# Two graph layers on eight cores: the last relu and addition on other engines, fewer leading transposes, new places for all jobs

**Profile.** The page is one execution under the profiler, slowest core; times in us unless marked ns, Lnnn a source line. Parts: engine busy times, 40 slices in busy tenths (PEclk is TensorE's granted clock), DMA queues, the critical chain, the costliest instruction groups (busy, mean ns, idle before and its releaser), DMA issues.

```text
span 195.3 us, 4005 instructions; the slowest of 8 cores (194.4 to 195.3 us)
## 1 busy us (share of the span) xinstructions
PE 185.2 (95%) x1330; PEld 149.7 (77%) x1330; DVE 163.6 (84%) x535; ACT 132.7 (68%) x291; POOL 84.0 (43%) x97
## 2 busy tenths in 40 slices
PE   7999999999999999999999999999999999999830
PEld 7876779767677778687968787676879999989820
DVE  0539999999999998789999999998673889896893
ACT  3589999778968999494789648998623150672522
POOL 1235966263226227433463424699500300566323
PEclk9999999999999999999999999999999999999995
DMA  4998992000000000000003000000000000000033
GB/s 147 251 328 242 142 316 85 3 0 0 3 2 0 3 0 0 2 7 0 0 3 107 0 2 3 0 0 3 0 0 3 2 0 3 0 2 0 3 107 107
DMA packets 8422, 9.17 MB, mean 47 GB/s; under 512 B 1361, under 2 KB 7122, under 8 KB 8402
## 3 DMA queue, kind: packets, MB, share of 16 engines
q1 hardware_dynamic: 8402, 8.92, 16.2%
HBM read 7.87 MB, written 1.05 MB: 46 GB/s over the span
## 4 chain that ended last, share of the span: by engine, by line
PE 93%; DVE 5%; POOL 1%; issue 1%; POOLq 0%
PE turned_bank L838 15%; PE out_bank L861 14%; PE job_bank L828 13%; PE job_bank L620 12%; PE job_bank L622 11%; PE job_bank L621 11%; PE turned_bank L628 4%; PE job_bank L688 1%; PE job_bank L690 1%; PE job_bank L689 1%; PE job_bank L743 1%; DVE adjacent L1289 1%; PE turned_bank L861 1%; DVE stats L1292 1%; DVE adjacent L1283 1%; PE turned_bank L620 1%
## 5 line engine op out<-in xcount | busy, mean ns | idle before, releaser
L1353 POOL TENSOR_TENSOR probs<-probs,row_inv 128x512 f32<-128x512 f32 x32 | 34.1, 1067 | 42.2 <-DVE row_inv L1142 42.2
L1049 ACT ACTIVATE probs<-probs,exp_bias 128x512 f32<-128x512 f32 x64 | 45.7, 715 | 3.0 <-DVE exp_bias L1133 3.0
L1133 DVE CUSTOM_DVE_ANT_0 probs<-job_bank,column_bias,row_neg_scale 128x512 f32<-128x512 f32 x64 | 46.5, 746 | 0.4 <-issue 0.4
L1151 DVE TENSOR_TENSOR turned<-turned_bank,edge_sent 128x512 f32<-128x512 f32 x64 | 41.9, 680 | 3.1 <-PE turned_bank L838 2.8
L838 PE MATMUL turned_bank<-ident,probs 128*128 128x128 f32 x256 | 34.5, 276 | 0.0
L838 PEld LDWEIGHTS turned_bank<-ident,probs 128*128 128x128 f32 x256 | 28.8, 141 | 7.0 <-issue 5.2
L1057 ACT ACTIVATE probs<-probs,row_inv 128x512 f32<-128x512 f32 x32 | 23.0, 718 | 8.9 <-DVE row_inv L1142 8.8
L861 PE MATMUL out_bank<-turned,value 128*64 128x256 f32 x192 | 22.9, 384 | 0.0
L1334 POOL TENSOR_TENSOR rstd<-var,neg_half 128x1 f32<-128x1 f32 (+1 forms) x12 | 7.9, 656 | 29.2 <-DVE var L1162 29.2
L861 PEld LDWEIGHTS out_bank<-turned,value 128*64 128x64 f32 x192 | 12.9, 136 | 7.7 <-issue 2.3
L530 POOL TENSOR_TENSOR edge<-edge,adjacent 128x512 f32<-128x512 f32 x8 | 10.7, 1346 | 17.1 <-ACT edge L1009 17.1
(11 more groups left out here) (208 smaller groups left out, 471.5 us busy)
## 6 DMA issues: line engine op xcount, KB each, us to landing
adjacent<-in_adj_t_dram SPq DMA_DIRECT2D x4, 512.0 KB, 9.5
x_turned<-in_x_t_dram SPq DMA_DIRECT2D x4, 256.0 KB, 6.5
adjacent<-in_W_qk_dram SPq DMA_DIRECT2D x4, 256.0 KB, 5.7
mix<-in_x_dram SPq DMA_DIRECT2D x2, 512.0 KB, 7.6
edge<-in_W_v_dram SPq DMA_DIRECT2D x1, 512.0 KB, 9.3
hop<-in_L_gnn_W_out_dram SPq DMA_DIRECT2D x1, 512.0 KB, 10.7
out_dram<-y SPq DMA_DIRECT2D x1, 512.0 KB, 3.0
out_dram<-adjacent SPq DMA_DIRECT2D x4, 128.0 KB, 1.7
```

The source lines that it names most:

```text
L1049: nc.scalar.activation(half, half, ACT.Exp, bias=exp_bias[:, u % STATS:u % STATS + 1], scale=-1.0, accum_out=row_sum[:, i:i + 1]).then_inc ...
L1133: nc.vector.tensor_tensor_reduce(out=unit_probs(s, u), in0=bank[plan.bank["score", u]][:, :], in1=column_bias[:, :], scale=row_neg_scale[: ...
L1151: nc.vector.tensor_tensor(turned[:, u % 2, :, i * P:(i + 1) * P], turned_bank[u % 2][:, :].rearrange("p (j i) -> p j i", j=NT), receivers( ...
L1353: nc.gpsimd.tensor_tensor(half, half, row_inv[:, i:i + 1].broadcast_to([P, N]), ALU.mult).then_inc(probs_written[u % NT].sem, 1)
```

**Old kernel.**

| | before |
|---|---|
| time, median of 3 (lowest to highest) | 197.58 us (197.49 to 198.01) |
| the profiled execution's own time | 196.99 us |
| its span, slowest core (all cores) | 195.3 us (194.4 to 195.3) |
| PE busy | 185.2 us (95%) |
| DVE / ACT / POOL busy | 163.6 (84%) / 132.7 (68%) / 84.0 us (43%) |
| chain that ended last | PE 93%, DVE 5%, POOL 1%, issue 1% |
| granted TensorE clock, mean over cores | 0.984 to 0.988 |

**Reference program.**

```python
# layer 0, x (512, 256), per head
attn = softmax(q @ k.T * 64 ** -0.5) * 0.33 + 0.33 * adj + 0.33 * exp(-adj)
x = layernorm(x + concat(attn @ v) @ W_out + b_out)
# layer 1
Xw = x @ Wv + bv
e = leaky_relu(Xw @ aw[:d] + (Xw @ aw[d:])[:, None] + ab, 0.2)
t = adj * exp(e);  t = t / (t.sum(-1) + 1e-12)
H = x @ Wk[0] + (t @ x) @ Wk[1] + (t @ t @ x) @ Wk[2] + bk.sum(0)
x = layernorm(x + relu(H))
```

**Patch.** Six things differ. (1) For row tiles 0, 1 and 2 of the last graph, the relu runs on ScalarE and the addition of the residual on GpSimd; before, one VectorE instruction did both. Tile 3 keeps it. Statistics are a job of their own, with its own place. (2) The last tile is normalised as (y - mean) * rstd in one VectorE instruction that no longer needs the shift, and moments write the variance ahead of the negated mean, each with a semaphore. (3) GpSimd makes the low halves of the hop weights (setup_hop0, setup_hop12) and, in step FIRST, of the next graph's x (x_split). (4) 32 leading transposes in place of 40. (5) All places of all lists are new. (6) Semaphore counts follow. edge_mask stays on VectorE. Of the lists of places, the diff shows those of the start and the end of the last.

```diff
--- before.py
+++ after.py
 BEFORE_JOBS = [
-    (14.392, "mask_rows", 0, 5.078), (17.614, "query", 0, 7.147), (26.24, "key", 0, 2.102)]
+    (15.954, "mask_rows", 0, 2.232), (22.55, "query", 0, 4.819), (23.564, "key", 0, 7.978)]
 
...
 LAST_SIDE = [
...
-    (29.255, "late_normalize1", 1), (29.495, "moments1", 0), (29.55, "late_normalize1", 2),
-    (30.004, "late_normalize1", 3), (30.537, "normalize1", 0), (30.635, "moments1", 1), (30.796, "normalize1", 1),
-    (31.215, "moments1", 2), (31.577, "normalize1", 2), (31.766, "moments1", 3), (31.817, "normalize1", 3)]
...
+    (23.291, "late_normalize1", 1), (23.301, "hop1_split", 3), (24.801, "stats1", 0), (24.906, "late_normalize1", 2),
+    (25.346, "lift1", 0), (25.504, "lift1", 1), (25.549, "late_normalize1", 3), (25.745, "lift1", 2),
+    (25.811, "moments1", 0), (26.638, "stats1", 1), (26.975, "normalize1", 0), (28.272, "stats1", 2),
+    (28.49, "moments1", 1), (28.748, "lift1", 3), (29.377, "moments1", 2), (29.493, "normalize1", 1),
+    (29.605, "normalize1", 2), (30.029, "stats1", 3), (30.085, "moments1", 3), (30.591, "normalize1", 3)]
 
...
+SETUPS_LOW_ON_POOL = ("setup_hop0", "setup_hop12")
...
 ROWS_ON_DVE = (3,)
+LIFT_ON_ACT = (0, 1, 2)
...
-EARLY = 40
+EARLY = 32
...
+        self.low = {item: n for n, item in enumerate(item for item in self.split if not self.low_on_pool(item[0]))}
...
+
+    def low_on_pool(self, name):
+        return name == "x_split" and self.layer0
...
+        def setup_low(eng, queue, plan, name, index):
+
+            eng.wait_ge(setup_high, plan.setup[name, index] + 1)
+            if name == "setup_hop0":
+                queue.tensor_tensor(w0_lo[:, index, 0:D], raw_hops[index][:, 0, :], f32(w0_hi[:, index, 0:D]), ALU.subtract)
+                last = queue.tensor_tensor(w0_lo[:, index, D:D + 2], att_proj[:, index, :], f32(w0_hi[:, index, D:D + 2]),
+                                           ALU.subtract)
+            elif name == "setup_hop12":
+                last = queue.tensor_tensor(w12_lo[:, index, :].rearrange("p (k d) -> p k d", k=2),
+                                           raw_hops[index][:, 1:3, :],
+                                           f32(w12_hi[:, index, :]).rearrange("p (k d) -> p k d", k=2), ALU.subtract)
+            else:
...
+        def x_low(eng, queue, plan, s, index):
+
+            high_written.wait(eng, s, plan.split["x_split", index] + 1)
+            return queue.tensor_tensor(x_lo[:, index, :], x_turned[:, index, :], f32(x_hi[:, index, :]), ALU.subtract)
...
-                split_written.wait(pe, s, plan.split[name, index] + 1)
+                if plan.low_on_pool(name):
+                    pe.wait_ge(x_low_written, index + 1)
+                else:
+                    split_written.wait(pe, s, plan.low[name, index] + 1)
...
@@ -1020,6 +1068,11 @@
                     for t in (2 * index,) if plan.last else (2 * index, 2 * index + 1):
                         nc.scalar.activation(x1_of[s][:, t, :], mix[:, t, :], ACT.Identity, bias=shift0[s][:, t:t + 1],
                                              scale=rstd0[s][:, t:t + 1]).then_inc(x1_written.sem, 1)
+                elif name == "lift1":
+                    if index in LIFT_ON_ACT:
+                        hops_summed.wait(act, s, index + 1)
+                        rows = y_of[s][:, index, :]
+                        nc.scalar.activation(rows, rows, ACT.Relu).then_inc(relu_written, 1)
...
@@ -1152,14 +1186,15 @@
                                         turned_bank[u % 2][:, :].rearrange("p (j i) -> p j i", j=NT),
                                         receivers(edge_sent, i), ALU.add).then_inc(turned_written.sem, 1)
 
-            def moments(s, tiles, stats, mean, var, neg_mean, stats_written, mean_written, var_written):
+            def moments(s, tiles, stats, mean, var, neg_mean, stats_written, mean_written, var_written, neg_mean_written):
 
                 stats_written.wait(dve, s, tiles.stop)
                 for t in range(tiles.start, tiles.stop):
                     nc.vector.bn_aggr(mean[s][:, t, :], stats[s][:, t, :]).then_inc(mean_written.sem, 1)
                 mean_written.wait(dve, s, tiles.stop)
-                nc.vector.tensor_scalar(neg_mean[s][:, tiles], mean[s][:, tiles, 0], -1.0, None, ALU.mult)
                 nc.vector.tensor_scalar(var[s][:, tiles], mean[s][:, tiles, 1], EPS_NORM, None, ALU.add).then_inc(var_written.sem, 1)
+                nc.vector.tensor_scalar(neg_mean[s][:, tiles], mean[s][:, tiles, 0], -1.0, None, ALU.mult
+                                        ).then_inc(neg_mean_written.sem, 1)
 
             def split(plan, s, name, index):
...
             def job(plan, s, name, index):
                 if name in SPLITS:
-                    split(plan, s, name, index)
+                    if not plan.low_on_pool(name):
+                        split(plan, s, name, index)
                 elif name in SETUPS:
-                    setup(plan, name, index)
+                    if name not in SETUPS_LOW_ON_POOL:
+                        setup_low(dve, nc.vector, plan, name, index)
...
                 elif name == "normalize1":
                     if index in ROWS_ON_DVE:
-                        shift1_written.wait(dve, s, index + 1)
-                        normalize_rows(y_of[s], y_of[s], rstd1[s], shift1[s], index).then_inc(last_rows[index], 1)
+                        rstd1_written.wait(dve, s, index + 1)
+                        rows = y_of[s][:, index, :]
+                        nc.vector.tensor_scalar(rows, rows, mean1[s][:, index, 0:1], rstd1[s][:, index:index + 1],
+                                                ALU.subtract, ALU.mult).then_inc(last_rows[index], 1)
...
                         out=rows, in0=bank[plan.bank[name, index]][:, 0:D],
                         scalar=alpha_inv[g][:, index:index + 1], in1=rows, op0=ALU.mult, op1=ALU.add
                     ).then_inc(hops_summed.sem, 1)
-                    hops_summed.wait(dve, g, index + 1)
-
-                    nc.vector.scalar_tensor_tensor(out=rows, in0=rows, scalar=0.0, in1=x1_of[g][:, index, :],
-                                                   op0=ALU.max, op1=ALU.add).then_inc(y_written.sem, 1)
-                    y_written.wait(dve, g, index + 1)
-                    nc.vector.bn_stats(stats1[g][:, index, :], rows).then_inc(stats1_written.sem, 1)
+                    if name == "late_diffuse1":
+                        lift(g, index, y_written.sem)
+                        y_written.wait(dve, g, index + 1)
+                        nc.vector.bn_stats(stats1[g][:, index, :], rows).then_inc(stats1_written.sem, 1)
+                elif name == "lift1":
+                    if index not in LIFT_ON_ACT:
+                        lift(s, index, last_lifted[index])
+                elif name == "stats1":
+                    dve.wait_ge(last_lifted[index], 1)
+                    nc.vector.bn_stats(stats1[s][:, index, :], y_of[s][:, index, :]).then_inc(stats1_written.sem, 1)
+
+            def lift(g, t, written):
+
+                hops_summed.wait(dve, g, t + 1)
+                rows = y_of[g][:, t, :]
+                nc.vector.scalar_tensor_tensor(out=rows, in0=rows, scalar=0.0, in1=x1_of[g][:, t, :],
+                                               op0=ALU.max, op1=ALU.add).then_inc(written, 1)
 
             def normalize_rows(dst, src, rstd, shift, t):
...
-            def reciprocal_root(s, tiles, var, neg_mean, rstd, shift, var_written, rstd_written, shift_written, count):
+            def reciprocal_root(s, tiles, var, neg_mean, rstd, shift, var_written, neg_mean_written, rstd_written, shift_written, count):
 
                 var_written.wait(pool, s, count)
                 nc.gpsimd.tensor_tensor(rstd[s][:, tiles], var[s][:, tiles], neg_half[:, tiles], ALU.pow).then_inc(rstd_written.sem, 1)
                 rstd_written.wait(pool, s, count)
+                neg_mean_written.wait(pool, s, count)
                 nc.gpsimd.tensor_tensor(shift[s][:, tiles], neg_mean[s][:, tiles], rstd[s][:, tiles], ALU.mult
                                         ).then_inc(shift_written.sem, 1)
...
+                    elif name == "x_split" and plan.low_on_pool(name):
+                        x_low(pool, nc.gpsimd, plan, s, index).then_inc(x_low_written, 1)
+                    elif name in SETUPS_LOW_ON_POOL:
+                        setup_low(pool, nc.gpsimd, plan, name, index)
...
+                    elif name == "lift1" and index in LIFT_ON_ACT:
+                        pool.wait_ge(relu_written, index + 1)
+                        rows = y_of[s][:, index, :]
+                        nc.gpsimd.tensor_tensor(rows, rows, x1_of[s][:, index, :], ALU.add).then_inc(last_lifted[index], 1)
```

More of the change, by code:

```diff
@@ L35 @@
 BEFORE_JOBS = [
-    (14.392, "mask_rows", 0, 5.078), (17.614, "query", 0, 7.147), (26.24, "key", 0, 2.102)]
+    (15.954, "mask_rows", 0, 2.232), (22.55, "query", 0, 4.819), (23.564, "key", 0, 7.978)]
 BEFORE_SIDE = [
```

(89 more changed lines are left out.)

64 lines of the change are left out of this document (32 added, 32 removed), and 22 rows, old and new, of tables (LAST_JOBS, LAST_SIDE).

**Estimate beforehand.** TensorE, busy 95% of the span with 93% of the wait chain, was taken as the bound. From 197.58 us, 0.8 (front), 0.9 (tail) and 0.3 (body) were subtracted, giving 195.6 us, range 194.2 to 197.4.

**Effect.** About level: a run takes 0.5% more time than it did.

| | before | after |
|---|---|---|
| time, median (lowest to highest) | 197.61 us (197.49 to 198.01, 4 runs) | 198.62 us (198.45 to 198.94, 4 runs) |
| ratio, 95% interval | | 1.005 (1.0038 to 1.0063) |
| the profiled execution's own time | 196.99 us | 198.55 us |
| span of a core, median of the eight, in that execution | 194.81 us | 196.42 us |
| the same over several executions | 195.3 us (17) | 196.25 us (4) |

In the profiled executions the span grew by 1.6 us, but the time by only 1.0 us, since the profiled execution of the kernel before was 0.6 us under its own median. The change took 1.2 us off the tail and put 2.7 us in front of the last matmul. The last row of the table leaves out how early or late the first real work began, which differs from one execution to the next, and there the change costs 2.5 us.

A forecast was written before the change was run, and what follows sets the result against it.

The forecast's parts named there:

- the tail: After the last matmul: a shorter VectorE queue and less work on the last tile save 0.9 us, allowing some queueing.
- the front: Leading transposes at the start: eight fewer let the mask rows and first product begin 0.8 us earlier.
- the body: Between start and tail: low halves move from VectorE to GpSimd, 0.3 us gained; effects of new places left unpriced.
- the way to the other side: Body: the new order makes TensorE wait for splits or banks over 2.5 us, giving 198.3 us; slower had chance 0.11.
- the mask rows could follow at once: Front: once the shortened transposes end, mask rows and first product start without waiting, within the 0.8 us.
- The price of a transpose: Front: each leading transpose dropped saves 0.09 to 0.11 us, so eight save 0.7 to 0.9 us.
- the three moved operations: Tail: moving three relu-additions of 0.42 us off VectorE shortens its queue after the last matmul by about 0.8 us.
- the one-pass normalise: Tail, last tile: the product between power and normalise goes, saving 0.3 us.

**Why the prediction was wrong.**

The prediction was 195.6 us against 197.6 before, from 0.8 us at the front, 0.9 us in the tail and 0.3 us in the body. The time came out at 198.62 us, 1.0 us slower.

**Main cause.** The new order of the jobs in the first step made TensorE wait. From the mask's first matmul to the end of the last one TensorE took 181.4 us where the kernel before took 178.9, and of these 2.5 us all but 0.2 were lost by the 35th us of the span. The tail gave 1.2 us back. The cores' spans grew by 0.9 us (195.3 to 196.25 over several executions), which leaves about 0.4 us of earlier start; that last figure is an estimate from the three others. The loss sits at two points of the order:

- The first scores stand ahead of key 1's product. That product (1.4 us) used to run while the low half of key 0 was made; now TensorE idles for it, 0.79 to 0.84 us in the list of waits of every core, and 0.9 us are lost there by matmul starts.
- att_product and its readers stand 6 places earlier. Its two 128x1 additions then run beside GpSimd's attention work and take 1.05 and 1.19 us, not 0.16, while they hold a PSUM bank that the next scores need: a wait of 1.36 to 1.38 us in every core, 1.6 us by matmul starts. With att_product alone put back, the additions took 0.16 us each and that wait was gone, but TensorE lost 0.75 us elsewhere, so that 0.7 us came back on TensorE (181.4 to 180.7 us) and 0.9 us in the spans (196.25 to 195.4).

**The body: the step that failed.** The prediction said that the rows didn't price the new places and still counted a gain of 0.3 us for the body; the body lost 2.5 us. The new places should have been given the largest uncertainty: they made nearly all of the outcome. The prediction did name waits for splits or banks of over 2.5 us as the way to the other side, with 198.3 us, and waits of that kind came; it gave a slower kernel 0.11. Part of it could be read ahead of the run: the lists put the first scores before key 1 and the high half of key 1's weights behind the first query, and the profile before had VectorE busy for 19.7 of the 21 us from 14 to 35, so there was little slack to absorb a change of order.

**Not the moved low halves, in this order.** GpSimd's added work was the strongest rival. With the low halves of the hop weights and of x back on VectorE and all new places kept, both waits stayed (1.4 and 0.8 to 1.1 us) and TensorE still lost 2.3 us in the first 35 us, so the order alone is enough for that loss. Later it lost another 1.6 us, and the profiled spans came to 197.6 us against 196.4. With the new assignments under the old places, the one core with a granted clock as high as before (0.989) showed TensorE waiting 2.3 us for GpSimd's scaled probabilities and 1.5 us behind a late edge sum, and both stood behind that work in GpSimd's queue. So moving it helped under the new places and harmed under the old ones: assignment and order can't be priced apart.

**What stays open.** No run has the new assignments without a loss. With key 1's product, its readers and att_product all put back, the wait for key 0 was gone, but a wait of 0.75 us for VectorE's reading of score banks and others took its place, and TensorE took 181.1 us, 0.3 less than in the changed kernel. So the two points are where the time is lost in the changed kernel, but taking them away returned 0.9 us at most. That VectorE's queue sets the pace there is argued from its 19.1 busy us of 21 in the changed kernel; it wasn't tried to free it.

**The front: right in kind, too large for the core that sets the time.** Eight transposes fewer were to bring 0.8 us. In the kernel before, that edit alone brought 0.7 us in the median core's span (195.3 to 194.6 us over several executions) but 0.4 us in the slowest core's and 0.3 us in the time (197.30 against 197.63 us, ratio 0.9974, interval 0.9947 to 1.0000). The step that failed is that the mask rows could follow at once: they wait for ScalarE's cast of a mask whose load lands at its own time, and in the core that was read ahead of the run that cast had long ended (at 6.5 us, the transposes at 8.31). In the changed kernel's slowest core the transposes ended at 7.25 us and TensorE then waited 1.36 us for the cast; two more cores waited 1.04 and 0.55 us and the other five didn't. There the transposes themselves ended late (7.3 to 8.1 us), as 20 to 28 of them were at the slow pace of 0.213 us against 14 to 22 in the profile before. The price of a transpose was read a little low as well: the eleven counted from 7 to 8 us are all that touch that stretch, and they start 0.109 us apart, not 0.09.

**The tail: right in kind, somewhat too small.** 0.9 us were forecast, 1.2 us came (8.17 to 6.97 us from the last matmul to the end). With relu and addition back on VectorE it was 8.24 us, so the three moved operations bring all of it, more than the 0.8 us forecast for them, and GpSimd's queue (three additions in 2.24 us, then powers of 0.55 to 0.72) didn't take it back. The 0.3 us forecast for the one-pass normalise doesn't show: 8.24 us with it, 8.17 us without. It wasn't run by itself.

**What to carry to other kernels.**

Where the order of jobs is searched anew, treat it as the largest term of the sum, and price it in the stage where two engines are both nearly full: look for a product that filled a wait, for the readers of each bank, and for who takes the bank next. A tiny VectorE addition of two SBUF operands is not tiny beside a GpSimd tensor operation, so no reader that frees a bank should stand behind one; here two such additions of 0.16 us took 2.2 us together. Fewer leading transposes bring time only down to the next thing that the first real work waits for, which is a load or a cast.

**What the runs showed of the hardware.**

- VectorE's additions of two 128x1 SBUF operands ended 0.02 us after the GpSimd operation that had started 0.01 and 0.09 us ahead of them, in all eight cores (1.04 and 1.19 us in place of 0.16). The Trainium skill (GPSIMD Engine Reference, Key points) says that GpSimd shares its SBUF interfaces with VectorE and that operations of VectorE in a 2-port perf mode or with two SBUF inputs contend for them; by that rule the two additions should suffer and the operations that read a PSUM operand shouldn't, and the trace agrees: turned <- turned_bank, edge_sent took 0.68 us on average over all 64, and 0.67 to 0.69 beside GpSimd or not.
- Two small operations of VectorE with a single SBUF tensor input were held up in the same way, in all eight cores of the changed kernel: a negation of 128x2 means took 1.26 us beside GpSimd's edge sum (0.16 alone), and a scaling of 128x4 mask values 1.01 us beside its probabilities (0.16 alone). Reciprocals of 128x1 sums took 0.17 us at most beside GpSimd. Which mode each of them ran in no trace tells.
- The leading transposes start 0.213 us apart at first and 0.109 us later, while the granted clock in the records reads 1.00 throughout. The turn came after 14 to 28 intervals, between 4.5 and 7.5 us, and differed from core to core; over all kept traces it came after 13 to 28. The Trainium skill (TensorE: Matmul & The Clock Gate, Part 1) says that the number of slow matmuls at the start varies from run to run; the traces agree, with 14 to 22 in the kernel before and 20 to 28 in the kernel after. A slow interval more costs 0.10 us, so within one execution it moves the end of the transposes by up to 0.8 us. The ranges of the two kernels overlap, and with the same 32 transposes other kernels had 13 to 28, so the difference between them isn't laid to the change.
- Behind an idle of 4.2 us the granted clock was 0.50 (the 1.2 GHz level) and matmuls of 512 columns started 0.43 us apart in place of 0.23, which cost another 1.2 us over the first six.
